# A DLRM interaction tower on one Trainium2 core: samples of 28 padded features, PSUM copies that walk the features innermost, and a 4 KB descriptor ring

## The chip, the cores and the metric

The kernel runs on one core of one Trainium2 chip. The metric is the device time of one execution in microseconds (us). The engines are TensorE (PE in the profile, with PEld for its weight loads), VectorE (DVE), ScalarE (ACT), GpSimd (POOL) and SyncE (SP).

## The reference, cut to what matters

For each of 2048 samples, 26 rows of 128 floats are fetched from 26 tables, the dense row is put behind them, and the products of all pairs of the 27 vectors are taken. The 351 products and the dense row go through three layers. All is in fp32.

```python
combined = jnp.concatenate([sparse_x, dense_x[:, None, :]], axis=1)   # [2048, 27, 128]
interact = jnp.einsum('bfd,bgd->bfg', combined, combined)
z = interact[:, _TRIU_I, _TRIU_J]                                     # 351 pairs, k=1
h = jnp.concatenate([z, r_dense_x], axis=1)                           # 479
h = jnp.maximum(h @ W_top1 + b_top1, 0.0)                             # 512
h = jnp.maximum(h @ W_top2 + b_top2, 0.0)                             # 256
y = h @ W_top3
```

## The kernel before, in words

The samples are worked off in 8 units of 256. A unit's features stand in one tile, `feat`, with the 128 dimensions on the partitions and, in each partition, sample after sample, 27 floats to a sample.

**Where the features come from.** Sixteen tables are gathered: POOL issues one indirect DMA for each table and each half unit of 128 samples (line 412, 32 a unit, 256 in all) into `emb`. `emb` holds one unit, so the gathers of the next unit overwrite it bank by bank, each group of four after a wait on `rows_full`, which TensorE raises when it has transposed the same bank of the unit before. Ten small tables are held in SBUF: DVE makes a one-hot matrix from the ids (line 717, 20 instructions of 1024 elements a unit, `hot`, two buffers), and TensorE multiplies high and low parts of the table with it (lines 452 and 453, 16 matmuls a table). The dense row is loaded as a tile. TensorE transposes four gathered tables at a time (line 438, a bank of 4 x 128 columns) or puts two held tables beside each other (2 x 256 columns) into one of three banks of `ps_feat`, and ACT copies each bank into `feat` (line 608, 13 banks a unit, and one copy of the dense row).

**The order.** `steps()` lists what each engine does in a unit. Its first part has the ten held tables with the first four transposed banks (the first half of the samples) between them, and towards its end layer 1 of the unit before. The second part has the other four transposed banks, the first four batches of products ("gram") and layer 2 of the unit before; the last part has gram batches 4 to 7, which need the second half's features. Every engine walks the same list, so that a late copy holds back what stands behind it on ACT and the matmuls that wait for it.

**The products.** A gram batch covers 32 samples: for each pair of samples one matmul of `feat` with itself, 54 columns (2 x 27), at PSUM partitions 0 or 64 (line 472). The profile has two instructions for such a matmul, 32 a batch. ACT copies the batch's bank into `gram` (line 623, partitions 0 to 118). After the eighth batch SP stores `gram` to DRAM, four DMAs of 28 rows, and loads the pairs back as `z`; the layers of a unit are done while the next one is worked on, and those of the last unit behind everything (in the last unit ACT issues half of the stores and loads, lines 328 and 334).

**Unit 0** also splits the held tables and the weights into high and low parts: ACT makes the high ones (lines 589 and 595) and a copy of the raw table in PSUM (line 585), DVE the low ones (lines 698, 702, 709). The six weight copies of line 595 stand on ACT right behind gram batch 0.

Of the kernel before, what the change touches and what calls it, by code (L numbers as in the profile page):

```python
# [30 lines left out]
def dlrm_tower_kernel(nc, x_t, ids_g, ids_h, gathered, held, w1, b1, w2, b2, w3, out):  # L31
    fp32 = mybir.dt.float32
# [11 lines left out]
    F = NG + 1 + NH  # L44
    DENSE = NG
    TILE = 128
    UNIT = UC // TILE
    S = 4
    SIDES = 2
    PAIR = S // SIDES  # L50
    M = PAIR * F
    SIDE = 128 // SIDES
    FR = F + 1
    ROWS_UP = SIDE * (SIDES - 1) + M + 1
    BANK = 512
# [24 lines left out]
    assert UNIT == 2 and N1 == 4 and N2 == 2 and NH % 2 == 0  # L80
    assert ZC * ZR == PAIRS and HR == 128 and PC * PIECES == HC and NH % PER_ROW == 0 and GB * M <= BANK

# [51 lines left out]
    with ctx:  # L134
# [45 lines left out]
        held_raw, held_l = raw_and_low("held_l", [HR, NH, HC, D])  # L180
        feat = sb("feat", [128, UC, F], fp32)
        feat_v = feat[:, :, :].rearrange("d b f -> d f b")
        den_h = sb("den_h", [128, S, GROUPS], f32r)
# [102 lines left out]
        def products_copy(i, b):  # L286
            src = ps_gram[0:ROWS_UP, (i * BATCHES + b) % GRING, 0:GB * M].rearrange("p (g c) -> p c g", g=GB)
            return gram[:, :, :, b * GB:(b + 1) * GB].rearrange("p s j g -> p (s j) g"), src

        def slot_of(i, bank):  # L290
            return (i * NE + place[bank]) % RING

        def feature_bank(i, kind, k):

            if kind == "rows":
                h, (first, n) = k // NB, BANKS[k % NB]
                src = ps_feat[:, slot_of(i, (kind, k)), 0:n * TILE].rearrange("d (f b) -> d f b", f=n)
                return src, slice(first, first + n), slice(h * TILE, (h + 1) * TILE)
            if kind == "held":
                src = ps_feat[:, slot_of(i, (kind, k)), 0:2 * UC].rearrange("d (f b) -> d f b", f=2)  # L300
                return src, slice(DENSE + 1 + 2 * k, DENSE + 3 + 2 * k), slice(0, UC)
            return dense[:].unsqueeze(1), slice(DENSE, DENSE + 1), slice(0, UC)

# [19 lines left out]
        def store_products(eng, i, which):  # L323

            for s in which:
                side, within = divmod(s, PAIR)
                row = side * SIDE + within * F
                eng.dma_start(products_dram[i % 2, s, :, :, :], gram[row:row + FR, within, :, :]).then_inc(gram_stored, 16)
# [96 lines left out]
        def _(pe):  # L425
# [127 lines left out]
            pe.wait_ge(numbered, 2)  # L553
            pe.wait_ge(cleared, 3)
            unit(0)
# [23 lines left out]
        def _(act):  # L579
# [17 lines left out]
            def features(i, kind, k):  # L597
                if (kind, k) not in act_nth:
                    return
                if kind == "dense":  # L600
                    act.wait_ge(dense_in, 16 * (i + 1))
                    reached(act, gram_done, i * BATCHES)
                elif kind == "rows":
                    act.wait_ge(rows_full, i * UNIT * NB + k + 1)
                else:
                    act.wait_ge(hot_used, i * NH + 2 * k + 2)
                src, f, b = feature_bank(i, kind, k)
                nc.scalar.copy(feat_v[:, f, b], src).then_inc(act_out, 1)  # L608

# [80 lines left out]
        def _(dve):  # L690
            nc.vector.memset(ident[:], 0.0).then_inc(cleared, 1)
            nc.vector.memset(ones[:], 1.0).then_inc(cleared, 1)
            nc.vector.memset(ps_gram[:], 0.0).then_inc(cleared, 1)

            def table_low(o):
# [26 lines left out]
            def features(i, kind, k):  # L722
# [3 lines left out]
                src, f, b = feature_bank(i, kind, k)  # L726
                nc.vector.tensor_copy(feat_v[:, f, b], src).then_inc(dve_out, 1)

# [146 lines left out]
```

## Time and profile before

| | |
|---|---|
| Median of 3 runs | 367.24 us (363.98 to 368.53) |
| Span of the profiled execution, its own time as far as the page gives one | 363.9 us |
| PE busy | 330.6 us, 91% |
| DVE busy | 247.8 us, 68% |
| ACT busy | 210.5 us, 58% |
| POOL busy | 246.4 us, 68% |
| Instructions | 9804 |

Busy time is the time in which an engine had an instruction at work. A matmul takes 0.2 to 0.3 us from start to end, but the next one starts long before it ends, so the pitch from start to start is what counts. The chain of waits follows the work that ended last back through what released it.

### The profile page before, as it was taken

Reading aid. Unit: us, or ns where it says so; the run is one execution under the profiler, and the core shown is the slowest. Engines: PE = TensorE matmul, PEld = TensorE weight load, DVE = VectorE, ACT = ScalarE, POOL = GpSimd, SP = SyncE. Lnnn points to the kernel's source line nnn. Section 1 sums busy time; section 2 is a strip of 40 time slices with the busy share of each in tenths; the row PEclk is TensorE's granted clock in tenths of the full one; section 3 lists DMA queues with packets and bytes.
Section 4 is the critical chain, followed back from the end, with each engine's and each line's share of the span. In section 5 each row is a group of like instructions: output and inputs, shape, how many; then the busy total and the mean of one; then the engine's idle time right before and its main releaser. Section 6 shows DMA issues by size and latency. Waiting matters only on the chain.

```text
span 363.9 us, 9804 instructions
## 1 busy us (share of the span) xinstructions
PE 330.6 (91%) x4178; PEld 311.3 (86%) x4178; DVE 247.8 (68%) x298; ACT 210.5 (58%) x282; POOL 246.4 (68%) x262
## 2 busy tenths in 40 slices
PE   0886769889999999999999999999999999989976
PEld 0876659789899989999899989999899889978974
DVE  4999717993589546993589547993589537970324
ACT  3699395534857375654856275644856375649222
POOL 5777777777777777777777777777777777770000
PEclk9999999999999999999999999999999999999989
DMA  7999325543256325463265425462256325320310
GB/s 209 369 339 274 98 52 154 149 102 87 67 146 177 109 54 139 109 174 77 68 154 150 129 55 146 100 180 75 70 153 187 90 54 152 92 59 11 92 35 1
DMA packets 32522, 44.93 MB, mean 123 GB/s; under 512 B 18935, under 2 KB 20607, under 8 KB 32478
## 3 DMA queue, kind: packets, MB, share of 16 engines
q1 hardware_dynamic: 23368, 25.95, 25.0%
q0 software_dynamic: 8192, 16.79, 18.0%
q10 hardware_dynamic: 918, 1.56, 1.4%
q8 instruction: 33, 0.54, 0.6%
q14 instruction: 11, 0.09, 0.1%
HBM read 38.07 MB, written 6.20 MB: 122 GB/s over the span
## 4 chain that ended last, share of the span: by engine, by line
PE 39%; DVE 37%; issue 9%; ACT 6%; DMA 5%; ACTq 1%; SPq 1%; DVEq 0%
DVE hot L717 31%; PE ps_gram L472 14%; PE ps_mix L490 5%; PE ps_feat L452 5%; PE ps_feat L453 4%; DMA held_raw<-in_held 4%; PE ps_mix L524 3%; PE ps_feat L438 3%; ACT feat L608 2%; DVE z_l L762 2%; DMA products_dram<-gram 2%; DVE held_l L702 2%; PE ps_mix L529 1%; PE ps_feat L490 1%; DVE h_l L755 1%
## 5 line engine op out<-in xcount | busy, mean ns | idle before, releaser
L412 POOL DMA_INDIRECT emb<-in_tbl,idx x256 | 245.8, 960 | 80.5 <-issue 76.8
L717 DVE TENSOR_TENSOR hot<-ids_row,ps_rows 128x1024 fp32r<-128x1024 int32 x160 | 185.4, 1211 | 15.4 <-PE ps_feat L453 11.1
L452 PE MATMUL ps_feat<-hot,held_h 128*128 128x256 f32 x640 | 163.1, 293 | 16.3 <-DVE held_l L698 10.2
L608 ACT COPY feat<-ps_feat 128x512 f32<-128x512 f32 x104 | 125.5, 1221 | 72.1 <-PE ps_feat L438 37.6
L453 PE MATMUL ps_feat<-hot,held_l 128*128 128x256 f32 x640 | 157.6, 284 | 0.0
L452 PEld LDWEIGHTS ps_feat<-hot,held_h 128*128 128x128 f32 x640 | 123.1, 192 | 19.6 <-issue 15.2
L453 PEld LDWEIGHTS ps_feat<-hot,held_l 128*128 128x128 f32 x640 | 123.4, 193 | 0.0
L472 PEld LDWEIGHTS ps_gram<-feat 128*54 128x54 f32 x2048 | 54.8, 130 | 13.5 <-issue 8.1
L472 PE MATMUL ps_gram<-feat 128*54 128x54 f32 x2048 | 59.9, 215 | 5.1 <-ACT feat L608 3.6
L438 PE MATMUL ps_feat<-ident,emb 128*128 128x128 f32 x256 | 39.9, 279 | 2.4 <-DMA emb<-in_tbl,idx 2.4
L623 ACT COPY gram<-ps_gram 119x432 f32<-119x432 f32 x64 | 34.9, 546 | 9.6 <-PE ps_gram L472 8.3
L635 ACT ACTIVATE h_h<-ps_mix,b_sb 128x256 fp32r<-128x256 f32 x28 | 12.8, 475 | 40.8 <-DVE h_x L770 40.8
L438 PEld LDWEIGHTS ps_feat<-ident,emb 128*128 128x128 f32 x256 | 28.9, 141 | 4.3 <-issue 2.6
L770 DVE TENSOR_SCALAR h_x<-ps_mix,b_sb 128x256 f32<-128x256 f32 x28 | 12.9, 478 | 28.7 <-PE ps_mix L490 28.7
L490 PE MATMUL ps_mix<-z_l,w1z_h 117*128 117x256 f32 x84 | 23.7, 282 | 0.0
L490 PE MATMUL ps_mix<-z_h,w1z_h 117*128 117x256 f32 x84 | 23.6, 281 | 0.0
L732 DVE TENSOR_TENSOR den_l<-dense,den_h 128x256 fp32r<-128x256 f32 x7 | 4.5, 638 | 28.1 <-ACT den_h L615 18.2
L490 PE MATMUL ps_mix<-z_h,w1z_l 117*128 117x256 f32 x84 | 23.5, 279 | 0.0
L490 PEld LDWEIGHTS ps_mix<-z_h,w1z_l 117*128 117x128 f32 x84 | 15.9, 189 | 0.0
L490 PEld LDWEIGHTS ps_mix<-z_l,w1z_h 117*128 117x128 f32 x84 | 15.9, 189 | 0.0
L490 PEld LDWEIGHTS ps_mix<-z_h,w1z_h 117*128 117x128 f32 x84 | 15.8, 189 | 0.0
L755 DVE TENSOR_TENSOR h_l<-h_x,h_h 128x256 fp32r<-128x256 f32 x32 | 13.5, 423 | 2.7 <-ACT h_h L635 1.7
(105 smaller groups left out, 258.2 us busy)
## 6 DMA issues: line engine op xcount, KB each, us to landing
ids_row<-in_ids_h SPq DMA_DIRECT2D x40, 256.0 KB, 4.6
products_dram<-gram SPq DMA_DIRECT2D x30, 189.0 KB
emb<-in_tbl,idx POOLq DMA_INDIRECT x256, 3.0
held_raw<-in_held SPq DMA_DIRECT2D x8, 512.0 KB, 10.6
z_raw<-products_dram SPq DMA_DIRECT2D x84, 26.0 KB
held_raw<-in_held ACTq DMA_DIRECT2D x2, 512.0 KB, 4.6
dense<-in_dense_t SPq DMA_DIRECT2D x8, 128.0 KB
w1z_raw<-in_W_top SPq DMA_DIRECT2D x3, 234.0 KB
```

What stands on the lines that cost most here:

```text
L412: pool.indirect_dma_start(emb[:, h, f, :], None, table, bass.IndirectOffsetOnAxis(ap=idx[:, i * UNIT + h, f:f + 1].bitcast(u32), axis=0),) ...
L438: ins = nc.tensor.transpose(ps_feat[:, slot_of(i, ("rows", k)), f * TILE:(f + 1) * TILE], emb[:, h, first + f, :], ident[:])
L452: nc.tensor.matmul(dst, held_h[:, o, c, :], hot[:, n % 2, c, :], start=c == 0, stop=False)
L453: ins = nc.tensor.matmul(dst, held_l[:, o, c, :], hot[:, n % 2, c, :], start=False, stop=c == HC - 1)
L472: ins = nc.tensor.matmul(ps_gram[side * SIDE:side * SIDE + M, nth % GRING, g * M:(g + 1) * M], two, two, start=True, stop=True)
L490: ins = nc.tensor.matmul(bank_of(j, "l1", k), *term, start=c == 0 and m == 0, stop=c == ZC and m == 2)
L608: nc.scalar.copy(feat_v[:, f, b], src).then_inc(act_out, 1)
L623: nc.scalar.copy(*products_copy(i, b)).then_inc(gram_act, 1)
L635: nc.scalar.activation(h1_h[:, k, :], bank_of(j, kind, k), ACT.Relu, bias=b1_sb[:, k:k + 1]).then_inc(h1_high, 1)
L717: nc.vector.tensor_tensor(hot[:, n % 2, chunks, :], bass.AP(ids_row, (n % SLOTS) * UC, [[SLOTS * UC, HR], [0, PC], [1, UC]]), row_nums[:, ...
L755: nc.vector.tensor_tensor(h1_l[:, k, :], h1_x[:, k % 2, :], h1_h[:, k, :].bitcast(fp32), ALU.subtract).then_inc(h1_low, 1)
L770: nc.vector.tensor_scalar(h1_x[:, k % 2, :], bank_of(j, kind, k), b1_sb[:, k:k + 1], 0.0, ALU.add, ALU.max).then_inc(h1_full, 1)
```

## The change

A sample has room for 28 floats instead of 27 (`FP`); the last is set to zero once, by a fourth memset on DVE, for which TensorE waits at the start. A matmul of line 472 has 56 columns instead of 54, and the copy of line 623 covers 120 partitions and still skips the padding. The dense feature goes from place 16 to place 26, so that each transposed bank fills four neighbouring places that begin at a multiple of four; the rows of `W_top1` are put in the new order on the host. The copies of line 608 used to take 128 (or 256) samples of one feature after the other; they now take, sample by sample, the bank's four (or two) features, from PSUM addresses 128 (or 256) floats apart. The SBUF ring for the descriptors of POOL's DMAs is 4096 bytes a partition; without the argument it is 16384.

```diff
-    DENSE = NG
+    DENSE = F - 1
...
-    M = PAIR * F
+    FP = -(-F // 4) * 4
+    M = PAIR * FP
...
-    ROWS_UP = SIDE * (SIDES - 1) + M + 1
+    ROWS_UP = SIDE * (SIDES - 1) + M
...
-        feat = sb("feat", [128, UC, F], fp32)
-        feat_v = feat[:, :, :].rearrange("d b f -> d f b")
+        feat = sb("feat", [128, UC, FP], fp32)
...
         def products_copy(i, b):
-            src = ps_gram[0:ROWS_UP, (i * BATCHES + b) % GRING, 0:GB * M].rearrange("p (g c) -> p c g", g=GB)
-            return gram[:, :, :, b * GB:(b + 1) * GB].rearrange("p s j g -> p (s j) g"), src
+            src = ps_gram[0:ROWS_UP, (i * BATCHES + b) % GRING, 0:GB * M].rearrange("p (g s f) -> p s f g", g=GB, f=FP)[:, :, 0:F, :]
+            return gram[:, :, :, b * GB:(b + 1) * GB], src
...
-                src = ps_feat[:, slot_of(i, (kind, k)), 0:n * TILE].rearrange("d (f b) -> d f b", f=n)
+                src = ps_feat[:, slot_of(i, (kind, k)), 0:n * TILE].rearrange("d (f b) -> d b f", f=n)
...
-                src = ps_feat[:, slot_of(i, (kind, k)), 0:2 * UC].rearrange("d (f b) -> d f b", f=2)
-                return src, slice(DENSE + 1 + 2 * k, DENSE + 3 + 2 * k), slice(0, UC)
-            return dense[:].unsqueeze(1), slice(DENSE, DENSE + 1), slice(0, UC)
+                src = ps_feat[:, slot_of(i, (kind, k)), 0:2 * UC].rearrange("d (f b) -> d b f", f=2)
+                return src, slice(NG + 2 * k, NG + 2 * k + 2), slice(0, UC)
+            return dense[:].unsqueeze(2), slice(DENSE, DENSE + 1), slice(0, UC)
...
-                row = side * SIDE + within * F
+                row = side * SIDE + within * FP
...
-            pe.wait_ge(cleared, 3)
+            pe.wait_ge(cleared, 4)
...
-                nc.scalar.copy(feat_v[:, f, b], src).then_inc(act_out, 1)
+                nc.scalar.copy(feat[:, b, f], src).then_inc(act_out, 1)
...
+            nc.vector.memset(feat[:, :, F:FP], 0.0).then_inc(cleared, 1)
...
-    place = gathered + [nt] + held
+    place = gathered + held + [nt]
...
-    nc = _bacc.Bacc("TRN2", target_bir_lowering=False, num_devices=1)
+    nc = _bacc.Bacc("TRN2", target_bir_lowering=False, num_devices=1, dynamic_dma_scratch_size=4096)
```

## Rows read from the trace of the kernel before

**Rows 1.** The page's head and its part 1, busy us and share of the span.

```profile
span 363.9 us, 9804 instructions
PE 330.6 (91%) x4178; PEld 311.3 (86%) x4178; DVE 247.8 (68%) x298; ACT 210.5 (58%) x282; POOL 246.4 (68%) x262
```

**Rows 2.** Windows of unit 4: us, then busy PE, PEld, DVE, ACT, POOL, clock, DMA.

```profile
183.55:202.80 19.25, 19.25 (x165) 19.25 (x163) 19.25 (x20) 11.11 (x12) 14.45 (x16) 1.00 0.57 159
203.80:224.30 20.50, 20.28 (x357) 18.67 (x358) 8.93 (x14) 12.10 (x19) 15.32 (x18) 1.00 0.35 82
```

**Rows 3.** Chain of waits through unit 4: start us, us, what.

```profile
183.55 2.31 DVE hot L717 x2
...
218.18 0.52 PE ps_mix L539 x2
218.71 3.40 PE ps_gram L472 x128
...
224.32 1.22 DVE hot L717
```

**Rows 4.** The page's part 5: group, count | busy us, mean ns | idle before, releaser.

```profile
L412 POOL DMA_INDIRECT emb<-in_tbl,idx x256 | 245.8, 960 | 80.5 <-issue 76.8
L608 ACT COPY feat<-ps_feat 128x512 f32<-128x512 f32 x104 | 125.5, 1221 | 72.1 <-PE ps_feat L438 37.6
L472 PE MATMUL ps_gram<-feat 128*54 128x54 f32 x2048 | 59.9, 215 | 5.1 <-ACT feat L608 3.6
L623 ACT COPY gram<-ps_gram 119x432 f32<-119x432 f32 x64 | 34.9, 546 | 9.6 <-PE ps_gram L472 8.3
```

**Rows 5.** Groups by line and shape, whole run, columns as in Rows 4.

```profile
L608 ACT COPY feat<-dense 128x256 f32<-128x256 f32 x8 | 5.8, 730 | 0.0
L585 ACT COPY ps_gram<-held_raw 128x1024 f32<-128x1024 f32 x4 | 4.1, 1024 | 0.0
```

**Rows 6.** Tile emb, whole run: duration ns min/median/max, first and last start.

```profile
L412 POOL DMA_INDIRECT emb<-in_tbl,idx x256: 940/945/1844, 4.2 to 326.8; - x128
```

**Rows 7.** Tile emb in the window 300 to 335 us.

```profile
L438 PE MATMUL ps_feat<-ident,emb x32: 270/272/328, 305.4 to 331.9; 128*128 128x128 f32 x32
...
DMA to landing us min/median/max: 2.5/2.5/3.7
```

**Rows 8.** Timeline of ACT, unit 0: start us, us, instruction [idle before it].

```profile
42.33 2.20 ACT L608 COPY feat<-ps_feat 128x512 f32<-128x512 f32 x2 [5.62 <-PE ps_feat L453]
...
48.24 1.16 ACT L608 COPY feat<-ps_feat 128x512 f32<-128x512 f32 x1
...
51.08 1.17 ACT L608 COPY feat<-ps_feat 128x512 f32<-128x512 f32 x1
```

**Rows 9.** Chain of waits, whole run: the last gram matmuls of unit 0.

```profile
52.35 3.43 PE ps_gram L472 x128
```

**Rows 10.** Timeline of DVE in unit 0.

```profile
20.58 1.23 DVE L702 TENSOR_TENSOR held_l<-ps_mix,held_h 128x1024 fp32r<-128x1024 f32 x1 [0.47 <-ACT ps_mix L585]
```

**Rows 11.** Waits, window 184 to 224.6 us: for whom, us in total, times, longest.

```profile
PEld ps_gram L472 <- ACT feat L608: 0.4, 1, 0.4
```

**Rows 12.** Chain of waits from the last unit on.

```profile
326.31 1.18 ACT feat L608
...
333.46 3.46 PE ps_gram L472 x128
...
338.17 6.04 DMA products_dram<-gram
```

**Rows 13.** Timeline of PE in the last unit, with the idle time before.

```profile
331.53 0.66 PE L438 MATMUL ps_feat<-ident,emb 128*128 128x128 f32 x4
...
333.46 0.31 PE L472 MATMUL ps_gram<-feat 128*54 128x54 f32 x4 [0.34 <-ACT feat L608]
```

**Rows 14.** Timeline of POOL, gathers longer than the median: the first, the last.

```profile
97.66 1.09 POOL L412 DMA_INDIRECT emb<-in_tbl,idx  x1 [0.30 <-issue]
...
260.36 1.17 POOL L412 DMA_INDIRECT emb<-in_tbl,idx  x1 [0.31 <-issue]
```

More of the change, by code:

```diff
@@ L80, in dlrm_tower_kernel @@
     assert UNIT == 2 and N1 == 4 and N2 == 2 and NH % 2 == 0
-    assert ZC * ZR == PAIRS and HR == 128 and PC * PIECES == HC and NH % PER_ROW == 0 and GB * M <= BANK
+    assert ZC * ZR == PAIRS and HR == 128 and PC * PIECES == HC and NH % PER_ROW == 0 and GB * M <= BANK and FR <= FP
     def merged(*spans):
@@ L726, in features @@
                 src, f, b = feature_bank(i, kind, k)
-                nc.vector.tensor_copy(feat_v[:, f, b], src).then_inc(dve_out, 1)
+                nc.vector.tensor_copy(feat[:, b, f], src).then_inc(dve_out, 1)
             def dense_part(i):
```

## The prediction

> **What bounds the kernel now.** I read the page's shares first [rows 1]: PE is busy 91% of the span, but shares are an average over stages, so I cut a middle unit in two. In its first stretch DVE is busy for all of 19.25 us, making one-hot matrices; in its second PE is busy for 20.28 of 20.50 us [rows 2]. The chain of waits alternates in the same way: DVE's hot instructions from 183.55, PE through the gram matmuls until the next unit's hot at 224.32, a period of 40.8 us [rows 3]. ACT has 11.1 and 12.1 busy us in the two stretches, so it has room, and its copies of features are not on the chain of a middle unit.
>
> The view that changes the answer is POOL's. It shows 68%, which looks harmless, but its idle time is 76.8 us of "issue" in front of 256 gathers, that is 0.30 us before each, and almost none of it is a wait for another engine [rows 4]. From 4.2 to 326.8 us it starts 256 gathers, (326.8 - 4.2)/255 = 1.265 us apiece, or 40.5 us a unit against the period of 40.8 [rows 6]. POOL runs at its own pace from start to end. The last gather starts at 326.8 and lands 2.5 to 3.7 us later, at 329.3 to 330.5; PE starts the last four transposes at 331.53 [rows 6, 7, 13]. So PE could come at most 1.0 to 2.2 us earlier there: a second bound stands right behind the first.
>
> **ACT's copies.** A copy of 512 elements out of PSUM, written 27 floats apart, takes 1221 ns; 256 elements written the same way take 730; 432 elements read 54 floats apart and written in runs of eight take 546; 1024 in a row take 1024 [rows 4, 5]. From the first two, (1221 - 730)/256 = 1.92 ns an element; from the last two, (1024 - 546)/592 = 0.81. The strided write is what costs, a strided read of PSUM does not show. A bank of four gathered features will be written in runs of four: bounded by 546 + 80 x 0.81 = 610 and 1221 ns, I take 610, the runs of eight being nearest. A bank of two held features is written in runs of two, between 610 and 1221; if each run costs what a lone element costs now, 256 runs take 730, and I take that. (The Trainium skill, Advanced Engine Details and Errata, Memory Cachelines, says of SBUF that lines are 16 bytes and two hits on a line absorb the latency; by that the held copies would also take about 610, and the sum below would come out 0.2 to 0.4 us lower.) A unit's 8 + 5 copies save 8 x 0.61 + 5 x 0.49 = 7.3 us of ACT, 59 us in all. Nearly all of it is room that nobody waits for. What is on the path:
> - Unit 0, 20.58 us: DVE waits 0.47 us for ACT's raw copy, which stands behind a held copy [rows 10]. That copy saves 0.49: -0.47 (bounds 0 and -0.47).
> - Unit 0, second half: gram batch 0 waits for the first copy at 42.33, a held one: -0.49. Behind six weight copies stand three copies of gathered banks between 48.24 and the start of the last gram batches at 52.35 [rows 8, 9], each with PE waiting: 3 x (1.17 - 0.61) = -1.68. Together -2.17 (bounds 0 and -2.4). The gathers of this unit are all started by 4.2 + 32 x 1.265 = 44.7 us and landed at most 3.7 us later [rows 6, 7], at 48.4, before the last copy could be at its turn.
> - Units 1 to 6: the last gram batches wait for a feature copy once a unit, 0.4 us on the weight load [rows 11]; PE idles only 0.22 us in that stretch [rows 2]. I take half of it, -0.1 a unit: -0.6 (bounds 0 and -1.3).
> - Unit 7: gram waits for the held copy at 326.31, -0.49, and for the last gathered copy, -0.34 [rows 12, 13].
>
> **The wider gram matmuls.** Four batches, 128 instructions, take 3.43 us [rows 9]. If their pitch goes with the columns, 56/54 adds 0.127 to each four batches; if it is set by something else, nothing; a gain from reads that begin at even addresses is possible, but the trace has nothing for it. PE is the bound where they stand, so I take the full price: 2 x 0.127 in units 1 to 6 and 0.127 in units 0 and 7, 14 x 0.127 = +1.78 (bounds 0 and +2.0).
>
> **Edits at nothing.** The fourth memset delays DVE by well under 1 us before its first hot, where it waits for ids; the 120th partition adds none of the free elements that set a copy's time; stores keep 28 rows; place and weight order move no instruction. Everything behind the last gram batch (the store, 6.04 us, and the layers) keeps its 363.9 - 333.46 = 30.4 us [rows 1, 12]. The shorter ring is a rival below; by itself it changes no instruction.
>
> **The sum**, against the profiled execution's 363.9 us. Up to unit 7: -0.47 - 2.17 - 0.6 + 1.52 + 0.13 = -1.59. In unit 7 PE would then reach the last transposes at 331.53 - 1.59 - 0.49 = 329.45; the gathers land at 329.3 to 330.5, middle 329.9, which gives back 0.45. Then -0.34 and +0.13: -1.59 - 0.49 + 0.45 - 0.34 + 0.13 = -1.84, so 362.1 us, 0.5% less. The profiled execution is as fast as the fastest run (363.98) and 3.3 us under the median of 367.24; I take the same difference from the median: **365.4 us**.
>
> The gather bound also caps the gain. Last transposes at 329.3 at the earliest, 1.93 us to the last gram batches less the wait of 0.34: they start at 330.9 instead of 333.46, and the end cannot come before 361.3, 0.7% less, however cheap ACT and PE become. Over 2% faster, 7.3 us, needs faster gathers.
>
> **The rivals.**
> *The copies stay slow* (0.13): reading PSUM 128 or 256 floats apart costs what the strided write cost. For it: no row reads so far apart. Against it: 54 floats apart costs nothing [rows 4]. Only the wider matmuls are left, 363.9 + 1.8 = 365.7; from the median 369.0. The Trainium skill has a rule that speaks against the change (same page and section): PSUM lines are 8 bytes, two floats, and every two consecutive elements should be contiguous; the page says it of matmuls, and for ACT's copy of the gram bank the trace shows no such price.
>
> *Ring laps* (0.12): three gathers 65 apart, the first at 97.66 and the last at 260.36, take 1.09 to 1.17 us instead of 0.94 [rows 14]. If that is the end of a ring, a quarter of the ring has it every 16 gathers, some 12 more, 12 x 0.19 = 2.3 us. The last landing moves to 332.2, 0.7 behind today's transposes: 363.9 + 0.7 - 0.34 + 0.13 = 364.4, from the median 367.7.
>
> *The ring is too short* (0.07, the other side): POOL may write a gather's descriptors only when an older gather has landed. Gathers now overlap: landing takes 2.5 to 3.7 us at a pitch of 1.26, three in flight at most. With room for three or more nothing happens. With room for two the pitch becomes 3.1/2 = 1.55, and 256 x 0.29 = 74 us are added, to some 438 us. As POOL has only 1.0 to 2.2 us of slack, it decides early: from (7.3 + 1.6)/256 = 35 ns a gather the kernel is over 2% slower. For it: the cut to a quarter. Against it: I know of no wait of this kind in the trace even at the start, where the queue is fullest. (The Trainium skill, DMA: Bandwidth & Descriptors, Terms and The descriptor swizzle, gives 16 bytes a descriptor and 9 reads and 9 writes per engine for a transfer to 128 partitions; an estimate from it is 4096/16/9 = 28 gathers in the ring, far more than three, so by the page this rival does not come.)
>
> **How the numbers follow.** My forecast 0.68, copies stay slow 0.13, laps 0.12, short ring 0.07. The first three lie within 2%, about what a measurement of this kernel can tell from no change. I leave 0.02 for faster by over 2% (gathers that become quicker) and put 0.08 on slower by over 2% (short ring, or runs of four that cost ACT far more than now). Range: from the cap, 361.3, if the runs fall like the profiled one, to 369.0, the copies that stay slow: 361.5 to 369.0. It takes in the spread of the runs, 363.98 to 368.53, less the gain.
>
> **What would show it.** Copies of gathered banks near 610 ns and of held banks between 610 and 730 in the groups by shape; gram batches 3 to 4% longer; no wait of DVE at 20 us; the gram batches of unit 0 ending 2 to 3 us earlier; a period of 40.8 to 41 us; POOL's last start still near 326.8 and, new, PE waiting for emb in unit 7. The prediction is wrong if POOL's gathers take other than 944 ns or start at another pitch, if the middle units change by more than 0.3 us, or if the copies do not fall.

## The result and the profile after

The kernel after takes **362.09 us**, the median of 4 executions (361.80 to 362.45), against 366.52 for the kernel before (363.98 to 368.53, 4 executions); the ratio is 0.9874, 95% interval [0.9834, 0.9913]. So it is faster by 1.3%, within the 2% that the forecast called no change, and inside the range (361.5 to 369.0), but near its low end: 3.3 us under the 365.4 forecast. The changed kernel is also steadier: 0.65 us between its executions, against 4.6. Medians here and below are of all executions, and ratios of the fast ones alone (those at most 1.5% above the kernel's fastest), so the two can differ a little.

The page's head, its part 1 and four groups of its part 5 answer to [rows 1, 4]:

```profile
span 360.0 us, 9805 instructions
PE 330.3 (92%) x4178; PEld 310.9 (86%) x4178; DVE 248.1 (69%) x299; ACT 155.7 (43%) x282; POOL 247.7 (69%) x262
...
L412 POOL DMA_INDIRECT emb<-in_tbl,idx x256 | 247.1, 965 | 80.5 <-issue 76.2
L608 ACT COPY feat<-ps_feat 128x512 f32<-128x512 f32 x104 | 64.3, 620 | 104.8 <-PE ps_feat L453 57.3
L472 PE MATMUL ps_gram<-feat 128*56 128x56 f32 x2048 | 61.4, 217 | 2.0 <-ACT feat L608 1.1
L623 ACT COPY gram<-ps_gram 120x432 f32<-120x432 f32 x64 | 33.3, 520 | 22.9 <-PE ps_gram L472 20.7
```

and the groups by shape have, for [rows 5],

```profile
L608 ACT COPY feat<-dense 128x256 f32<-128x256 f32 x8 | 5.5, 690 | 0.0
```

The copies fell from 1221 to 620 ns, 61 us of ACT in all. The span fell by 3.9 us. Four marks, read from the timelines of both kernels, say where:

| from, to | before | after | difference | forecast |
|---|---|---|---|---|
| start to the last gram batches of unit 0 | 52.35 | 50.06 | -2.29 | -2.64 |
| there to unit 7's first conversion of z | 267.04 | 268.28 | +1.24 | +1.05 |
| there to the last gram copy | 17.56 | 17.53 | -0.03 | -0.25 |
| the last gram copy to the end (the tail) | 26.9 | 24.1 | **-2.8** | **0** |

(The second row's forecast is 1.52 + 0.13 - 0.6.) Each stretch of the body came within 0.4 us of its forecast, all three within 0.8. What was missed stands behind the last gram batch, where nothing had been forecast at all.

**Unit 0.** The timelines of DVE, ACT and PE in the kernel after, in order of time, answering to [rows 8 to 10]:

```profile
13.62 1.22 DVE L703 TENSOR_TENSOR held_l<-ps_mix,held_h 128x1024 fp32r<-128x1024 f32 x1 [0.31 <-ACT ps_mix L585]
...
20.42 1.21 DVE L703 TENSOR_TENSOR held_l<-ps_mix,held_h 128x1024 fp32r<-128x1024 f32 x1
...
47.57 0.58 ACT L608 COPY feat<-ps_feat 128x512 f32<-128x512 f32 x1
...
49.34 0.62 ACT L608 COPY feat<-ps_feat 128x512 f32<-128x512 f32 x1
...
50.06 1.14 PE L472 MATMUL ps_gram<-feat 128*56 128x56 f32 x36 [0.40 <-ACT feat L608]
```

The three gathered copies are 0.6 us each instead of 1.17. DVE's wait at 20.58 is gone, but a wait of 0.31 stands at 13.62 ahead of it, where a table had landed later (ACT starts on it at 11.56, before at 11.18), so only 0.16 us came of 0.47.

**Unit 7.** PE's timeline and its waits from 318 us on (for whom, us in total, times, longest), answering to [rows 13]:

```profile
330.75 0.63 PE L438 MATMUL ps_feat<-ident,emb 128*128 128x128 f32 x4 [0.66 <-DMA emb<-in_tbl,idx]
```

```profile
PE ps_feat L438 <- DMA emb<-in_tbl,idx: 0.7, 1, 0.7
```

and the chain of waits, answering to [rows 12]:

```profile
328.06 2.55 DMA emb<-in_tbl,idx
330.61 0.14 issue
330.75 0.63 PE ps_feat L438 x4
331.37 4.47 PE ps_gram L472 x160
...
337.09 5.44 DMA products_dram<-gram
```

The second bound has arrived: PE waits for the last gathers. POOL's last start is 328.06 and not 326.8 [rows 6].

**The tail.** Here ACT issues six of the fifteen loads of late z, then runs unit 6's two activations `h` and converts late z for layer 1. ACT's timeline before,

```profile
344.23 3.79 ACTq L334 DMA_DIRECT2D late_z_raw<-products_dram  x6
348.08 0.84 ACT L640 ACTIVATE h<-ps_mix,b_sb 128x256 f32<-128x256 f32 x2 [4.24 <-issue]
348.81 0.40 ACT L632 CAST late_z_h<-late_z_raw 117x256 fp32r<-117x256 f32 x1
```

two windows of the same kernel, with the columns of [rows 2],

```profile
344.20:349.70 5.50, 3.33 (x29) 3.13 (x27) 0.52 (x2) 1.18 (x4) 0.00 (x0) 1.00 0.31 67
349.70:353.60 3.90, 3.88 (x20) 3.88 (x21) 1.60 (x4) 0.77 (x2) 0.00 (x0) 0.56 0.01 2
```

and the same two views after:

```profile
342.55 2.55 ACTq L334 DMA_DIRECT2D late_z_raw<-products_dram  x6
345.15 0.84 ACT L640 ACTIVATE h<-ps_mix,b_sb 128x256 f32<-128x256 f32 x2 [2.42 <-PE ps_mix L529]
345.88 0.40 ACT L632 CAST late_z_h<-late_z_raw 117x256 fp32r<-117x256 f32 x1
```

```profile
342.50:348.70 6.20, 5.52 (x42) 5.12 (x42) 1.33 (x4) 1.87 (x6) 0.00 (x0) 1.00 0.28 61
348.70:352.50 3.80, 3.70 (x27) 3.09 (x27) 2.57 (x8) 1.17 (x3) 0.00 (x0) 1.00 0.00 0
```

Before, the six issues take 3.79 us, and `h` starts late "<-issue"; after, 2.55 us, and `h` starts when PE's layer 2 is done. Before, PE then has nothing to do for 2.46 us between two starts (347.26 to 349.72), and in the 3.9 us behind that its granted clock is 0.56, that is mostly the 1.2 GHz level, with layer 1's matmuls 213 ns apart and not 119. After, the clock is 1.00 throughout. The chain of waits of the kernel before, which I had open, names the place:

```profile
345.95 0.40 ACTq L334
...
346.38 1.65 ACTq L334
348.03 0.05 issue
348.08 0.84 ACT h L640 x2
```

One DMA issue of 1.65 us among five of 0.4. In that moment SP's seventh issue takes 1.33 us too; after, the only long issue is SP's eighth (1.40 us), when ACT has issued all six. A store that is 0.6 us shorter (5.44, was 6.04) is visible as well. What stops the issues, and which part of the change moved it, is left to the experiments.

### The profile page after: what moved, and what is told of

Read it like the earlier page. It is cut to its first block, busy times and chain, and to the rows that moved or that the text cites. A ratio compares the mean times of both kernels' runs of the same rounds, so it can differ in the third digit from the quotient of the medians.

```text
span 360.0 us, 9805 instructions
## 1 busy us (share of the span) xinstructions
PE 330.3 (92%) x4178; PEld 310.9 (86%) x4178; DVE 248.1 (69%) x299; ACT 155.7 (43%) x282; POOL 247.7 (69%) x262
## 4 chain that ended last, share of the span: by engine, by line
PE 39%; DVE 35%; issue 10%; DMA 6%; ACT 4%; POOL 4%; SPq 1%; POOLq 0%; ACTq 0%; DVEq 0%
DVE hot L718 28%; PE ps_gram L472 15%; PE ps_mix L490 5%; PE ps_feat L452 5%; PE ps_feat L453 4%; PE ps_feat L438 4%; POOL emb L412 4%; PE ps_mix L524 3%; DMA held_raw<-in_held 3%; DVE held_l L703 2%; DVE z_l L763 2%; DMA products_dram<-gram 2%; PE ps_mix L529 1%; DVE h_l L756 1%; ACT h_h L635 1%
## 5 line engine op out<-in xcount | busy, mean ns | idle before, releaser
L412 POOL DMA_INDIRECT emb<-in_tbl,idx x256 | 247.1, 965 | 80.5 <-issue 76.2
L608 ACT COPY feat<-ps_feat 128x512 f32<-128x512 f32 x104 | 64.3, 620 | 104.8 <-PE ps_feat L453 57.3
L472 PEld LDWEIGHTS ps_gram<-feat 128*56 128x56 f32 x2048 | 56.3, 132 | 10.3 <-issue 8.6
L472 PE MATMUL ps_gram<-feat 128*56 128x56 f32 x2048 | 61.4, 217 | 2.0 <-ACT feat L608 1.1
L623 ACT COPY gram<-ps_gram 120x432 f32<-120x432 f32 x64 | 33.3, 520 | 22.9 <-PE ps_gram L472 20.7
L490 PE MATMUL ps_mix<-z_l,w1z_h 117*128 117x256 f32 x84 | 23.6, 282 | 0.0
```

Of the source, the lines that this page charges most:

```text
L412: pool.indirect_dma_start(emb[:, h, f, :], None, table, bass.IndirectOffsetOnAxis(ap=idx[:, i * UNIT + h, f:f + 1].bitcast(u32), axis=0),) ...
L472: ins = nc.tensor.matmul(ps_gram[side * SIDE:side * SIDE + M, nth % GRING, g * M:(g + 1) * M], two, two, start=True, stop=True)
L490: ins = nc.tensor.matmul(bank_of(j, "l1", k), *term, start=c == 0 and m == 0, stop=c == ZC and m == 2)
L608: nc.scalar.copy(feat[:, b, f], src).then_inc(act_out, 1)
L623: nc.scalar.copy(*products_copy(i, b)).then_inc(gram_act, 1)
```

## The experiments

Ratios are to the kernel before, run on the same chip beside each group of kernels. Its medians are 367.15 us for before_again, ring15k, walk27 and fewer_gathers, 366.45 for pad_oldwalk, before_fill, before_split and cols54, 366.89 for before_shift82, after_shift8 and cols54_shift82, and 366.8 for cols54_shift18.

**before_again**, the kernel before, unchanged.

> The kernel before, unchanged, for a second profile and more times. In the two profiles at hand the part from the last gram copy to the end takes 26.9 us before and 24.1 us after, though no instruction of it differs. Theory T1 (chance): in that profile ACT's sixth load of pairs stood 1.65 us in its queue, the layers behind it came late, PE fell to the lower clock for 18 matmuls (213 ns instead of 119 apart). It is luck of the run; this run's profile may show 24 to 27 us, and the times scatter over 364 to 368.5 us again. Rival T2 (fixed): the old layout always has it; 26.9 us again and a narrow spread of times.

366.56 us (362.77 to 369.40, 12 executions), ratio 0.9992 [0.9948, 1.0036]. A second trace of the old layout, span 365.4: the same 26.9 us of tail, a 1.61 us issue on ACT at 347.49, PE idle 2.46 us, clock 0.61 in the 4 us behind. So the tail was no accident of one trace; the narrow spread of times, the other half of T2, did not show. The body differs: unit 0's last group of 128 takes 4.62 us here under a lower clock, and the last gram copy starts at 338.46, not 336.95.

**ring15k**, the kernel after with a larger ring.

```diff
-    nc = _bacc.Bacc(..., dynamic_dma_scratch_size=4096)
+    nc = _bacc.Bacc(..., dynamic_dma_scratch_size=15360)
```

> The changed kernel with a descriptor ring of 15360 bytes instead of 4096 (16384 does not fit beside the padding). If the short ring costs something (laps), POOL's last gather starts at about 326.8 us instead of 328.06, the gathers over 1000 ns fall from 17 to 12, PE's last transposes start 0.6 to 0.8 us earlier and the time is 0.5 to 0.8 us less than the changed kernel's 362.1, ratio to before about 0.986. If the ring costs nothing, the last gather starts at 328.0 again and the time is within 0.3 us of the changed kernel.

361.08 us (360.65 to 361.80), ratio 0.9844 [0.9795, 0.9894], span 359.9. The last gather starts at 327.78 (after: 328.06), 18 gathers last over 1000 ns (after: 17; before: 12). The two spans differ by 0.1 us and the intervals of the two ratios overlap, so the ring's length changes nothing that can be told from zero, though the median is 1.0 us under that of the kernel after; the extra long gathers don't come from it. They have an order: in the kernel before, the gathers over 1000 ns behind the 60th are numbers 72, 137 and 202 (counted from 0), 65 apart; in the kernel after they are 70, 135, 200, then 85, 150, 215, then 127 and 192, and ring15k has the same eight and number 248. The step of 65 stays with a ring of 16384, 15360 or 4096 bytes, so it is not the end of a ring.

**walk27**, the new walk alone: 27 floats a sample, 54 columns, the ring as before.

```diff
-    FP = -(-F // 4) * 4
+    FP = F
```

> The changed walk of the copies and the dense feature last, but samples of 27 floats without padding, 54 columns, and the ring of 16384 bytes. If the length of the runs sets the copy's time, gathered banks take 600 to 620 ns as in the changed kernel, the middle units' period is 40.5 to 40.7 us (no wider matmuls) and the time is 0 to 1.5 us under the changed kernel's. If the runs have to stand on multiples of 16 bytes, as the padding makes them, the copies take 700 to 1000 ns, ACT delays unit 0 again by 0.4 to 1.5 us, and the time is that of the changed kernel or up to 1 us more.

363.23 us (360.09 to 365.27, 12 executions), ratio 0.9916 [0.9872, 0.9961], span 363.5. Two groups of its page:

```profile
L608 ACT COPY feat<-ps_feat 128x512 f32<-128x512 f32 x104 | 75.7, 731 | 97.3 <-PE ps_feat L453 52.3
L472 PE MATMUL ps_gram<-feat 128*54 128x54 f32 x2048 | 59.8, 215 | 2.4 <-ACT feat L608 1.5
```

The walk gives 490 of the 601 ns a copy, the padding the other 111 (with the old walk the padding is worth 48, see pad_oldwalk). The 731 ns are a mean of two kinds: the 64 copies of gathered banks, runs of four, take 680 on average, and the 40 of held banks, runs of two, 812; in the kernel after they take 591 and 667. So the second expectation held for the copies: the runs have to stand on multiples of 16 bytes. The time is 1.1 us over that of the kernel after, about as it said, but not for its reason: unit 0 lost only 0.3 us. Unit 0's last gram batches start at 50.32, the period is 40.69, the last gram copy starts at 334.98, 0.9 us ahead of the kernel after. All of that is lost in the tail, 28.5 us: ACT's fifth issue takes 2.01 us, PE has 2.90 us between two starts, and the clock is 0.50 for 4.9 us. Its executions split: four with a mean granted clock of 1.0 take 360.1 to 361.5 us, eight with 0.991 to 0.995 take 363.1 to 365.3. Walk27 has the faster body; what it lacks is the tail.

**fewer_gathers**, the kernel after with one gather left out in each of units 1 to 7 (those rows are stale).

> The changed kernel with one gather left out in each of the units 1 to 7 (the last table of the second half; those rows keep the first unit's data): 249 gathers instead of 256, so POOL ends 8.7 us earlier. In the changed kernel's profile PE waits 0.74 us for the last gathers before the last transposes. If POOL's pace is the second bound, the last transposes come 0.7 us earlier and the time falls by 0.6 to 0.8 us. If that wait is covered by something else (ACT, the gram copies), it falls by under 0.2 us.

361.79 us (360.30 to 363.00), ratio 0.9868 [0.9815, 0.9921], span 359.4. PE no longer waits for a gather, and the last transposes start at 329.96, 0.79 earlier; the last gram copy starts at 335.13 (-0.74). The gather bound of unit 7 costs the kernel after 0.6 to 0.8 us of its trace and not more.

**pad_oldwalk**, the padding and the short ring, with the old walk and the dense feature at 16.

```diff
+    FP = -(-F // 4) * 4
-    M = PAIR * F
+    M = PAIR * FP
...
-        feat = sb("feat", [128, UC, F], fp32)
+        feat = sb("feat", [128, UC, FP], fp32)
```

> The kernel before with samples padded to 28 features and the short ring, but with the old walk (feature by feature out of each bank, dense feature still at 16). Theory A (two separate gains: the walk pays in unit 0 and unit 7's copies, the padding pays in the tail): feature copies stay at about 1220 ns, the last gram batches of unit 0 start at 52.3 as before, the period is 40.9; but the products' store takes 6.13 us from first issue to the loads' start as in all three padded kernels traced, not 6.73 to 6.75 as in the three unpadded ones, ACT's six loads are all issued before the queue stalls, PE's idle time ahead of the first layer-1 chunk on late z is below 1.3 us, the granted clock stays full, and from the last gram copy to the end 24.1 us pass as against 26.9. Span 363.9 + 1.5 (wider matmuls) - 2.8 = 362.6, narrow spread. Theory B (the tail's gain comes from the walk or from chance): the tail takes 26.9 us and the span is 365.4.

364.96 us (363.35 to 368.74), ratio 0.9973 [0.9933, 1.0013], span 363.1. The group of copies on its page, and ACT's timeline in the tail:

```profile
L609 ACT COPY feat<-ps_feat 128x512 f32<-128x512 f32 x104 | 121.1, 1173 | 75.0 <-PE ps_feat L454 36.2
```

```profile
345.54 2.55 ACTq L335 DMA_DIRECT2D late_z_raw<-products_dram  x6
348.14 0.84 ACT L641 ACTIVATE h<-ps_mix,b_sb 128x256 f32<-128x256 f32 x2 [2.42 <-PE ps_mix L530]
```

Theory A held: period 40.89, unit 0 at 51.6, and a tail of 24.2 us with a full clock. **The padding made the tail** (the short ring came with it here, but ring15k has a tail of 24.3 us without it). In the body the padding costs what the wider matmuls cost, and in this trace unit 0's last group of gram matmuls also ran under a lower clock, so the last gram copy starts at 338.86. Over all executions the two nearly cancel.

**before_fill**, the kernel before with work for PE in its gap.

```diff
                 l1_chunk(j, n, 0)
+            for _n in range(20):
+                nc.tensor.matmul(bank_of(j, "l2", 0), w1d_h[:, 0:128], dense_of(j)[0][:, :, :], start=True, stop=True)
             for c in range(ZC):
```

> The kernel before with 20 extra 256-column matmuls on PE, written to a bank that nothing reads yet, after the twelve layer-1 matmuls on the last unit's dense features and ahead of its wait for late z; they fill the 2.46 us in which PE was idle. Theory A (PE's idle time lets the granted clock fall to 1.2 GHz, and that costs 18 matmuls 94 ns each): the layer-1 matmuls after the gap are 119 ns apart, not 213, and the span is 1.7 us shorter, about 362.2 and ratio about 0.995. Rival (the low clock has another cause, the wait alone costs the time): 213 ns apart as before, ratio 1.00 to 1.006.

365.42 us (363.96 to 370.24), ratio 0.9964 [0.9919, 1.0009], span 364.6. ACT is caught as before (its timeline), yet the clock holds (two windows):

```profile
346.38 3.81 ACTq L334 DMA_DIRECT2D late_z_raw<-products_dram  x6
```

```profile
346.40:351.30 4.90, 4.90 (x43) 4.90 (x42) 0.03 (x1) 1.06 (x4) 0.00 (x0) 1.00 0.31 67
351.30:355.10 3.80, 3.80 (x33) 3.78 (x32) 1.94 (x5) 0.78 (x3) 0.00 (x0) 1.00 0.06 13
```

The tail is 25.5 us, 1.45 less than 26.9, and the first conversion stands 4.59 us behind the loads' start, as before (4.58): so 1.45 is the price of the clock alone (forecast 1.7). The interval of the ratio still holds 1, as unit 0 fell late in this trace (its last gram batches at 54.40).

**before_split**, SP issues twelve of the fifteen loads, ACT three.

```diff
-                load_pairs(sp, i, slice(0, 3) if is_last(i) else slice(None))
+                load_pairs(sp, i, slice(0, 4) if is_last(i) else slice(None))
-            load_pairs(act, UNITS - 1, slice(3, None))
+            load_pairs(act, UNITS - 1, slice(4, None))
```

> The kernel before, but of the last unit's fifteen loads of products SP issues twelve and ACT three, instead of nine and six. Theory A (ACT is held by a DMA issue that stalls in the full queue, so its activations of unit 6 and its conversion of late z come late, PE idles 2.46 us and the clock falls): ACT's three loads end 1.3 us after its first, before any stall; its first activation follows layer 2 at once, PE idles 1.3 us or less, the clock stays full, and the tail shrinks by 1.5 to 2.8 us: ratio 0.992 to 0.996 and a narrower spread than before's. Rival 1 (the loads' landing sets PE's wait, ACT's stall is covered): PE idles as long as before and the ratio is 1.00. Rival 2 (SP's longer row of issues delays the last chunk): a new wait ahead of the third chunk gives the gain back, ratio 0.998 to 1.004.

366.70 us (363.31 to 372.17), ratio 0.9973 [0.9936, 1.0009], span 365.9. ACT's timeline:

```profile
346.18 1.26 ACTq L334 DMA_DIRECT2D late_z_raw<-products_dram  x3
347.74 0.84 ACT L640 ACTIVATE h<-ps_mix,b_sb 128x256 f32<-128x256 f32 x2 [1.96 <-PE ps_mix L529]
350.83 0.41 ACT L632 CAST late_z_h<-late_z_raw 117x256 fp32r<-117x256 f32 x1 [2.24 <-DMA late_z_raw<-products_dram]
```

Rival 1 held, and my theory A fell: ACT is free and `h` comes early, but the first chunk has not landed; the conversion stands 4.65 us behind the loads' start, as before (4.58), and the tail is 27.0. PE has 2.54 us between two starts, and the clock is 0.66 behind them. So the issue held on ACT is not the only cause: whatever stops the issues stops the data too. The last of the first chunk's loads was issued at 347.38, ahead of the held issue (SP's seventh, 1.18 us at 348.65), and landed 3.4 us later. In the DMA view the kernel before moves 54 to 194 GB/s in the slices of 0.2 us from 345.2 to 347.6, then 9 to 19 up to 348.6. The one packet between that is not of the loads is on queue 8, of the kind "instruction":

```profile
q1 hardware_dynamic: 314, 0.07, 27.4%
q10 hardware_dynamic: 175, 0.04, 15.1%
q8 instruction: 1, 0.02, 5.5%
```

That is the DMA view of the kernel before, window 346.5 to 347.7 us: queue, packets, MB, share. The packet is 16384 bytes, from 346.56 to 347.63. There are 33 of them in the whole run, the last but one at 336.2. PE and PEld have 2 x 4178 = 8356 instructions, 32.6 blocks of 256. In the nine traces of kernels without extra matmuls at the start the last one falls when PE has started 8205 to 8215 of them, while it runs the twelve layer-1 matmuls on late dense features: these are fetches of PE's own program. (With 328 instructions more there are 34, see before_shift82.) (The Trainium skill, Advanced Engine Details and Errata, Sequencer and Instruction Queues, gives an instruction cache line of 16 KB, 256 instructions; the 33 packets of 16384 bytes agree.) This made a new theory: **the fetch stops the loads**, and what counts is how long after the loads' start it comes.

| kernel | fetch behind the loads' start, us | caught in its issues | tail, us |
|---|---|---|---|
| before_fill | 1.8 | ACT and SP | 25.5 (PE filled) |
| before_again | 1.8 | ACT and SP | 26.9 |
| walk27 | 1.9 | ACT and SP | 28.5 |
| before, before_split | 2.3 | ACT and SP; SP | 26.9; 27.0 |
| ring15k | 2.6 | SP's 7th | 24.3 |
| after | 2.7 | SP's 8th | 24.1 |
| fewer_gathers, pad_oldwalk, cols54 | 2.9, 3.1, 3.1 | SP's 8th | 24.3, 24.2, 24.4 |

The lowest three rows are the padded kernels' traces. From the first issue of the store to the first of the loads they take 6.13 to 6.15 us and the unpadded ones 6.73 to 6.75; PE's program isn't moved by that. So the loads start 0.6 us sooner against PE's program, and ACT's six issues, 2.55 us, are through before the fetch. The fetch itself wanders by as much from trace to trace (8.6 to 9.2 us behind the store's first issue), so the margin is small: 2.6 us at the least against 2.55.

**before_shift82** puts that to the test in the kernel before: idle matmuls at the start, which only move PE's program.

```diff
             pe.wait_ge(cleared, 3)
+            for _n in range(82):
+                nc.tensor.matmul(ps_feat[0:M, 0, 0:M], ident[:, 0:M], ident[:, 0:M], start=True, stop=True)
             unit(0)
```

> The kernel before with 82 extra 54-column matmuls at the start of PE's program, into a bank that the first real transposes overwrite, run while PE has nothing to do (it starts its first matmul at 10 us). They only move everything that follows by 164 instructions, so that the points where a 16 KB block of instructions is fetched by DMA fall elsewhere: of the 33 such fetches on queue 8, the last stands at 346.56 to 347.63 us in the kernel before, in the middle of the fifteen loads of products, and at PE's instruction 8353 to 8361 in three kernels. Theory A (this fetch is what holds the loads and their issue, so late z lands late, PE idles and its clock falls): the last fetch ahead of the loads moves to some 336 us and the next to 350 or later, no DMA issue of the loads takes over 0.7 us, the first chunk of late z is converted 3.4 us after the loads' start instead of 4.6, PE idles under 1.5 us, full clock, and the tail from the last gram copy takes 23.5 to 25 us instead of 26.9: ratio 0.991 to 0.995. Rival (the stall belongs to the number of DMAs in the queue, and the fetch only stands beside it): the same stall at the same load, 26.9 us, ratio 1.00.

365.06 us (364.17 to 366.72), ratio 0.9989 [0.9946, 1.0032], span 363.0. The timelines of PE at its start and of ACT in the tail:

```profile
2.28 10.93 PE L556 MATMUL ps_feat<-ident 128*54 128x54 f32 x164 [2.28 <-DVE ps_gram L695]
13.13 0.39 PE L452 MATMUL ps_feat<-hot,held_h 128*128 128x256 f32 x1
...
346.12 2.56 ACTq L334 DMA_DIRECT2D late_z_raw<-products_dram  x6
348.73 0.84 ACT L642 ACTIVATE h<-ps_mix,b_sb 128x256 f32<-128x256 f32 x2 [3.06 <-PE ps_mix L529]
349.46 0.40 ACT L634 CAST late_z_h<-late_z_raw 117x256 fp32r<-117x256 f32 x1
```

I had miscounted: each of these matmuls is two with two weight loads, so the program moved by 328 instructions, a block and 72, and the fetch went to 344.2, not 336. It stands ahead of the loads (346.1) all the same, and among them there is none: no issue is long, the first conversion comes 3.34 us behind the loads' start, the clock behind the gap is 1.00, and the tail is **24.3 us, in the unpadded kernel**. The whole run has 34 fetches, one more, as 328 more instructions should have. The ratio is inconclusive, since the 82 matmuls held up PE's first real one by 3 us.

**after_shift8** is the counter-test: 8 such matmuls in the kernel after.

> The kernel after with 8 extra 54-column matmuls at the start of PE's program, where it is idle: 16 instructions, so that the last fetch of instructions, which stands at 345.24 us, 2.7 us behind the start of the loads, comes some 0.9 us earlier, 1.8 us behind their start, as in walk27 (1.9) and in the kernel before (2.3). Theory A (the fetch and its place among the loads make the tail): an issue of ACT is caught (1.4 to 2 us), late z's first chunk is converted 4.5 us after the loads' start instead of 3.3, PE idles 2.4 us or more in one piece, the granted clock falls for 18 to 34 matmuls, and the tail grows from 24.1 to 26 to 28 us: span 362 to 364, ratio 0.990 to 0.997. Rival (padding itself makes the tail short): 24.1 us and a ratio of 0.986 to 0.988 as for the kernel after.

362.96 us (360.58 to 365.33), ratio 0.9918 [0.9885, 0.9950], span 363.5. ACT's timeline, and a window behind PE's gap:

```profile
343.78 3.96 ACTq L334 DMA_DIRECT2D late_z_raw<-products_dram  x6
347.80 0.84 ACT L642 ACTIVATE h<-ps_mix,b_sb 128x256 f32<-128x256 f32 x2 [3.85 <-issue]
```

```profile
349.40:353.30 3.90, 3.86 (x24) 3.86 (x25) 1.50 (x4) 0.41 (x1) 0.00 (x0) 0.70 0.01 1
```

The fetch comes 1.9 us behind the loads' start, ACT's fifth issue takes 1.79 us, PE has 2.07 us between two starts (I had expected 2.4), the clock falls to 0.70, and the padded kernel has a tail of **26.4 us**. Eight idle matmuls at the start give back 2.3 of the tail's 2.8 us in this trace. The rest, 0.5, is about the shorter store. The traced execution is the slowest of the ten, with its last gram copy 1.2 us late as well; the median is 362.96 us, so how many of the other executions were caught is not known.

**cols54**, the kernel after, with 54 moving columns a gram matmul and 56 stationary ones.

```diff
+                        real = feat[:, b0:b0 + PAIR, 0:F]
-                        ins = nc.tensor.matmul(ps_gram[side * SIDE:side * SIDE + M, nth % GRING, g * M:(g + 1) * M],
-                                               two, two, start=True, stop=True)
+                        ins = nc.tensor.matmul(ps_gram[side * SIDE:side * SIDE + M, nth % GRING, g * MC:(g + 1) * MC],
+                                               two, real, start=True, stop=True)
```

> The kernel after, but the moving side of each gram matmul takes the 54 real columns of two samples (27 of every 28), so that eight batches fill 432 floats of a bank again instead of 448; the stationary side keeps its 56. Theory A (the pitch of a gram matmul goes with its moving columns): 25.7 ns apiece instead of 26.6, 128 in 3.43 us, period 40.70 instead of 40.885, span shorter by 7 x 0.185 = 1.3 us less what unit 7's gathers give back (PE waits for them already, so up to 1 us): 359.2 to 360.0 against 360.0. Rival (a moving operand that jumps over a float every 27 costs PE more than two columns): pitch at or above 26.6, span 360.0 or more.

361.51 us (360.86 to 361.56, 4 executions), ratio 0.9842 [0.9788, 0.9897], span 359.8. DVE's timeline, with two starts of the same z conversion one unit apart, and the gram matmuls' group of the page:

```profile
154.48 1.09 DVE L765 TENSOR_TENSOR z_l<-z_raw,z_h 117x256 fp32r<-117x256 f32 x3
...
195.35 0.75 DVE L765 TENSOR_TENSOR z_l<-z_raw,z_h 117x256 fp32r<-117x256 f32 x2
```

```profile
L474 PE MATMUL ps_gram<-feat 128*56 128x54 f32 x2048 | 61.3, 217 | 1.6 <-ACT feat L610 1.1
```

The period is 40.87 here and 40.88 on average, as after (40.89), against 40.69 in walk27; the rival held. The matmuls themselves say the same: from the first to the last start of a batch's 32 take 797 ns in the kernel before and in walk27, 824 after and 822 here. The moving columns alone don't set the price. Whether the 56 stationary columns do, or the jump over a float, isn't separated.

**cols54_shift82** and **cols54_shift18**, for a faster version: cols54 with 82 and with 18 matmuls at the start.

> The kernel after with gram matmuls that stream 54 columns (as before) and with the same 82 extra matmuls at the start. Theory A: no load is caught by a fetch, the second gap ahead of layer 1's second chunk (0.8 us) goes as well, and the tail takes 23.0 to 23.7 us instead of 24.4: span 358.9, median 360.7, ratio 0.982, faster than before and after. Rival: the fetches moved elsewhere cost as much there (DVE or gathers late in some unit), span 359.8 or more.

362.07 us (361.42 to 363.15), ratio 0.9915 [0.9882, 0.9948], span 360.8. The tail is 23.6 us, as forecast and the shortest so far, but the span is 1.9 us over the forecast 358.9: unit 0's last gram batches start at 51.53, as PE's start was held up to 13.96 us.

> cols54 with 18 extra matmuls at the start instead of 82. The traces of the two kernels with 82 show that each of these matmuls is recorded as two matmuls and two weight loads, so 82 of them moved the program by 328 instructions, which is one 256-instruction block and 72 more, and took 10.9 us, which delayed PE's first real matmul from 10.2 to 13.1 and 14.0 us; 18 of them make the same 72 and take about 2.4 us, while PE is idle. Theory A (the place of the fetch within the block is what counts, and the lost time in unit 0 was the length of the extra matmuls): last gram copy at 335.4 as in cols54, no load's issue over 0.7 us, tail 23.6 us as in cols54_shift82, span 359.0, median 360.8, ratio 0.982 to 0.985, the fastest of all. Rival (with the fetch in another place, unit 0 or a gather is hit instead): last gram copy at 336 or later, span 359.8 or more, ratio 0.985 or above.

362.34 us (360.38 to 363.62), ratio 0.9900 [0.9868, 0.9932], span 359.2. No long issue, tail 23.6 us again, last gram copy at 335.53: the trace is the shortest of all, and as forecast. The times are not: some executions have a mean clock of 0.986 to 0.995, and the traced one has a lower clock in its second slice of the span, in unit 0. Nothing here beats the kernel after beyond the intervals; ring15k and cols54 are level with it.

## Why the prediction came out as it did

- **Copies.** Gathered banks: 610 ns forecast, 591 measured on average (577 to 655). Held banks: 730 forecast, 667 measured (624 to 698), inside the bounds but 63 ns under. By the Trainium skill's line of 16 bytes (Advanced Engine Details and Errata, Memory Cachelines) the forecast took 610 for the held ones too; the measured 667 lies midway between that and 730. The trace of walk27 agrees with the lines: there the runs don't begin on one, and the copies take 680 and 812 ns. The first rival didn't show in ACT's copies: reading 128 floats apart, they run at 1.15 ns an element. The Trainium skill's rule on PSUM (same page and section), which it gives for matmuls, has no counterpart in these copies.
- **Unit 0.** -2.29 against -2.64. The term at 20.58 was the miss: 0.16 of 0.47. The value depends on landings; in four more traces of the old walk in which PE wasn't held up at the start these batches start at 51.6, 52.5, 54.3 and 54.4, in the seven of the new walk at 49.7 to 50.5. In before_fill the first bank's transposes start at 15.66 instead of 14.31 and unit 0 is 2 us later at its end; after, they start at 15.12 and cost nothing. My sum rested on one of the better executions. These marks scatter over 2.8 us with the old walk and over 0.8 with the new one; that the shorter copies do this is argued from the traces alone. They don't take away the spread of the times: walk27, with short copies and the old tail, spreads over 5.2 us, and pad_oldwalk, with the old copies and the short tail, over 5.4. (The forecast took at most 3.7 us for a gather's landing from a window late in the run; over the whole run the maximum is 4.5, which changes nothing here.)
- **Wider gram matmuls.** The period is 40.885 against 40.70, +0.19; forecast +0.25 less 0.1. The size was right: a batch's 32 matmuls take 824 ns instead of 797, 3.4% more. The reason, that the pitch goes with the columns, is not shown: taking the two moving columns away again changed nothing (cols54).
- **Unit 7.** The gather bound came as forecast, 0.7 us of waiting, but POOL's last start is 328.06 where I had it "still near 326.8": its gathers take 247.1 us, 1.3 more. Seventeen gathers are over 1000 ns instead of twelve; the padded kernels have 17 to 21, the unpadded ones 10 to 12. The ring isn't the cause (ring15k has 18); every padded kernel has the long gathers in several series 65 apart, the unpadded ones in one, and why stays open. Fewer_gathers bounds the damage at 0.8 us.
- **The ring.** No short ring: ring15k is level. No laps either: the three gathers that the rival took for the end of a ring stand 65 apart with a quarter of the ring too (70, 135, 200), and not 16.
- **The tail: the step that failed.** "Everything behind the last gram batch (the store, 6.04 us, and the layers) keeps its 363.9 - 333.46 = 30.4 us" stood under the edits at nothing, with no cover named. It lost 2.8 us. The store of padded rows is 0.6 shorter (why wasn't tried; it goes with rows that begin at partitions 28 and 92 instead of 27 and 91, in every trace). The other 2.2 are there because PE's instruction fetch then falls behind ACT's loads: the first chunk is converted 1.25 us sooner after the loads' start (3.33, was 4.58), and the clock stays up, 1.45 us by before_fill. Together these are 0.5 more than was measured, and that is about what the fetch still costs in its new place, where it holds SP's eighth issue and the second chunk: with no fetch among the loads, the padded kernels cols54_shift82 and cols54_shift18 have tails of 23.6 us, against 24.4 in cols54 and 24.1 in the kernel after. The cap of 361.3 for the span rested on the same sentence, and the measured span is 360.0. That the median still lies in the range is luck: with the 1.8 us between span and time (next point) the cap stands for an execution of 363.1, and the median is 362.09. The range held because its lower end, 361.5, left these 1.8 us out.
- **The profiled execution.** I took it for one as fast as the fastest run and added 3.3 us to reach the median. But a time is 1.8 us above its span (361.8 and 360.0 for the kernel after), so that trace, of 363.9 us, belongs to an execution of some 365.8. It lay near the median, and 1.8 was the figure to add, or 2.1 as the executions of the kernel after fell (360.0 traced, 362.09 median). Of the miss of 3.3 us, 2.1 lie in the span (362.1 forecast, 360.0 measured: the tail's 2.8 less the 0.8 by which the body's gain fell short) and 1.2 in this step.

## What to carry to other kernels

Read the tail of a kernel as closely as its loop: an edit "at nothing" still moves transfers against everything else that uses the DMA engines, the instruction fetches among them, and one issue of 1.65 us among issues of 0.4 in the chain of waits is a question to answer before a forecast. A wide spread of times, with one granted clock in some executions and another in the rest, can be a sign of such a near miss. To place the gain of a change made of parts, put each part alone in a kernel and cut the trace at marks; the best part here, the walk, brought the last gram copy 2.0 us forward in its trace and the end only 0.4, until the other part moved the tail.

## What the runs showed of the hardware

- When a 16 KB fetch of PE's program (0.9 to 1.9 us, 33 in the run, one for each 256 instructions) falls among small loads, DMA issues of SP and ACT take 1.2 to 2.0 us instead of 0.4, and loads already issued land late: 3.2 to 3.4 us behind their issue (after, before_split), at most 1.9 with no fetch among them (the second chunk of cols54_shift18). Moving the fetch by idle instructions moved the traced tail by 2.3 to 2.6 us, once in each direction.
- PE without work for 2.1 to 2.9 us between two starts came back, wholly or in part, at the 1.2 GHz level: granted clock 0.50 to 0.70 over the next 4 to 5 us (matmuls of 256 columns 213 ns apart); with gaps of 0.6 to 1.3 us, or with 20 idle matmuls in the gap, it didn't.
- A copy of 512 floats by ACT into SBUF took 1221 ns written 27 floats apart and 1173 written 28 apart. In runs of four it took 680 with samples of 27 floats and 591 with 28; in runs of two 812 and 667.
- Self-products of 56 stationary and 56 moving columns instead of 54 and 54 cost 0.19 us for the 256 recorded gram matmuls of a unit; 56 stationary and 54 moving ones, these with a jump over one float in 28, cost the same.
